# Five of 26 denominator passes of a graph attention replaced by accumulating transfers and one pass of ones

**Profile.** One profiled execution on the slowest core, in us unless ns is written; L12 is line 12 of the kernel. 1 busy time (PEld: TensorE's weight loads), 2 busy tenths in 40 slices (PEclk: granted clock), 3 DMA queues, 4 the chain that ended last, 5 costly groups with the idle time before them and its releaser, 6 DMA issues.

```text
span 2423.5 us, 43105 instructions
## 1 busy us (share of the span) xinstructions
PE 2369.8 (98%) x18673; PEld 1479.7 (61%) x18673; DVE 1835.4 (76%) x2246; ACT 650.4 (27%) x1804; POOL 98.2 (4%) x142
## 2 busy tenths in 40 slices
PE   8998999999999999899999999999999999999998
PEld 6665699999999984433333333333333444587786
DVE  6888488889899989799999999999999711111322
ACT  4666511222223332160100000222210311233333
POOL 0000000000000000000000000000000210000000
PEclk9999999999999999999999999999999999999999
DMA  8999410110101113200100001111220533111221
GB/s 251 315 317 287 130 33 19 36 39 29 40 32 39 42 60 100 96 16 23 28 25 22 23 23 40 55 62 62 74 73 17 177 143 91 57 52 52 73 84 61
DMA packets 148992, 193.65 MB, mean 80 GB/s; under 512 B 83984, under 2 KB 86472, under 8 KB 148419
## 3 DMA queue, kind: packets, MB, share of 16 engines
q1 hardware_dynamic: 118819, 151.30, 20.6%
q10 hardware_dynamic: 25824, 25.96, 3.4%
q0 software_dynamic: 4160, 13.63, 1.5%
HBM read 131.65 MB, written 48.13 MB: 74 GB/s over the span
## 4 chain that ended last, share of the span: by engine, by line
PE 55%; DVE 1%; DMA 1%; issue 0%; ACT 0%; POOL 0%; ACTq 0%; SPq 0%; POOLq 0%; DVEq 0%; PEldq 0%
PE a_acc L1413 36%; PE a_acc L1468 9%; PE a_acc L1455 4%; PE a_pz L1468 3%; PE a_pz L1438 3%; PE a_acc L1428 0%; DVE a_st L1348 0%; DMA l_zres<-z 0%; DMA out_dram<-l_zres 0%; DVE a_wgt L1345 0%; DMA hbuf<-x 0%; DVE l_zres L1375 0%; DVE shared L1378 0%; DVE l_st L1381 0%; DVE a_wgt L1321 0%
## 5 line engine op out<-in xcount | busy, mean ns | idle before, releaser
L1413 PE MATMUL a_acc<-a_wgt,hbuf 128*32 128x416 f32 x9984 | 874.1, 513 | 5.4 <-DVE a_wgt L1321 5.4
L1413 PEld LDWEIGHTS a_acc<-a_wgt,hbuf 128*32 128x32 f32 x9984 | 300.0, 110 | 579.6 <-issue 573.4
L1085 PE MATMUL a_acc<-hbuf,a_wgt 128*128 128x129 f32 x5408 | 605.8, 275 | 2.0 <-DVE a_wgt L1052 2.0
L1085 PEld LDWEIGHTS a_acc<-hbuf,a_wgt 128*128 128x128 f32 x5408 | 605.6, 192 | 2.4 <-DVE a_wgt L1052 2.4
L1052 DVE SCALAR_TENSOR_TENSOR a_wgt<-shared,f_qj,adjT 128x512 f32<-128x512 f32 (+1 forms) x728 | 505.5, 711 | 60.1 <-PE a_acc L1085 6.0
L1321 DVE SCALAR_TENSOR_TENSOR a_wgt<-shared,f_qj,adjT 128x1664 f32<-128x1664 f32 x208 | 400.5, 1945 | 17.6 <-PE a_acc L1413 1.5
L1321 DVE SCALAR_TENSOR_TENSOR a_wgt<-a_rho_b,f_qj,adjT 128x1664 f32<-128x1664 f32 x208 | 400.3, 1944 | 17.2 <-PE a_acc L1413 1.7
L1468 PE MATMUL a_acc<-l_parts,l_cols 128*128 128x512 f32 x1040 | 256.7, 396 | 4.7 <-DVE shared L1375 1.8
L1468 PEld LDWEIGHTS a_acc<-l_parts,l_cols 128*128 128x128 f32 x1040 | 195.5, 189 | 54.2 <-issue 4.1
L1375 DVE SCALAR_TENSOR_TENSOR l_zres<-a_acc,l_rdeg,l_zres 128x512 f32<-128x512 f32 x10 | 7.5, 751 | 213.5 <-PEq L1472 205.1
L1586 ACT CAST l_cols<-adjT 128x512 fp32r<-128x512 uint8 (+1 forms) x208 | 112.2, 541 | 207.3 <-PE a_acc L1468 108.7
(11 more groups left out here) (198 smaller groups left out, 1560.4 us busy)
## 6 DMA issues: line engine op xcount, KB each, us to landing
shared<-in_adj_dram SPq DMA_DIRECT2D x25, 556.0 KB
l_rest<-in_adj_dram SPq DMA_DIRECT2D x25, 556.0 KB
l_rest<-in_adj_dram SPq DMA_DIRECT2D x25, 551.5 KB
shared<-x SPq DMA_DIRECT2D x39, 256.0 KB, 2.7
x<-l_x POOLq DMA_DIRECT2D x26, 256.0 KB, 4.0
a_xin<-x ACTq DMA_DIRECT2D x26, 256.0 KB, 2.7
x<-a_xin ACTq DMA_DIRECT2D x26, 256.0 KB, 2.0
p_xin<-x SPq DMA_DIRECT2D x26, 256.0 KB, 2.7
```

Of the source, the lines that this page charges most:

```text
L1085: last = nc.tensor.matmul(bank[m][:, (i - i0) * (d + 1):(i - i0 + 1) * (d + 1)], wgt[n % W][:, i * P:(i + 1) * P], h[:, j, head, :], start ...
L1413: last = nc.tensor.matmul(acc[u % 2][k][32 * g:32 * g + 32, :].rearrange("p (t c) -> p t c", c=32), weights[k], streams[:, :, 32 * g:32 * ...
```

**Timings so far.**

- time, median of 3 runs: 2421.03 us (2418.46 to 2424.09)
- profiled execution, its time: 2425.3 us
- profiled execution, span: 2423.5 us
- TensorE matmul busy (PE): 2369.8 us (98%)
- VectorE busy (DVE): 1835.4 us (76%)
- ScalarE busy (ACT): 650.4 us (27%)
- GpSimd busy (POOL): 98.2 us (4%)
- matmuls of layer 2's sums, L1413: 874.1 us busy, 36% of the chain that ended last

**Task.**

```python
def _L2_gnn_ref(h, adj_mat, W_lin, attn_w):
    g = (h @ W_lin.T).reshape(n, N_HEADS, N_HIDDEN)
    a_l, a_r = (attn_w[:N_HIDDEN], attn_w[N_HIDDEN:])
    el = jnp.einsum('nhd,d->nh', g, a_l)
    er = jnp.einsum('nhd,d->nh', g, a_r)
    e = el[:, None, :] + er[None, :, :]
    e = jnp.where(e >= 0, e, NEG_SLOPE * e)
    mask = (adj_mat == 0)[:, :, None]
    e = jnp.where(mask, -jnp.inf, e)
    a = jax.nn.softmax(e, axis=1)
    attn_res = jnp.einsum('ijh,jhf->ihf', a, g)
    return attn_res.reshape(n, N_HEADS * N_HIDDEN)
```

**Patch.** In rounds 1 to 15 the denominators of the source tiles 1, 5, 9, 13 and 17 are no longer summed by TensorE's third pass. ScalarE multiplies the block of weights by `Bj`: for tile 1 straight into the buffer `den_sum`, for the other four into `scaled`, and GpSimd issues a transfer that adds `scaled` to `den_sum`. The next product into `scaled` waits for that transfer. At the round's last tile TensorE waits for the four transfers and runs one pass with a block of ones over `den_sum`. The ring of weights has three buffers in place of four (the fourth is `scaled`), and VectorE takes the buffer of a summed tile again only when ScalarE has read it as well. `den_sum` lies in the buffer of `w_nb`, which is loaded after the last round. ScalarE's scaling of the heads is spread over the rounds, and the normalising of a round comes after the third product of the next. The diff, with the changed signatures left out:

```diff
@@ -1139,8 +1139,9 @@
     FD = HT * P
     G = 4
     C = HT * 32
-    W = 4
+    W = 3
     U = 2 * H
+    SUMMED = [1, 5, 9, 13, 17]
     with ExitStack() as ctx:
         first = ctx.enter_context(ExitStack())
 
@@ -1150,7 +1151,8 @@
         def sem(name):
             return ctx.enter_context(nc.semaphore("a2_" + name))
         turned = sb("turned", [P, 3, HT, 32])
-        wgt = sb("wgt", [P, W, FD])
+        wgt = sb("wgt", [P, W + 1, FD])
+        scaled = wgt[:, W, :]
         rho_b = [shared, sb("rho_b1", [P, FD])]
         normed = sb("normed", [P, HT, d])
         rden = sb("rden", [P, HT])
@@ -1185,6 +1187,8 @@
         z_in, z_out, xT_out = ([sem(f"{n}{i}") for i in range(2)] for n in ("z_in", "z_out", "xT_out"))
         z_t = scr["z"].rearrange("(t p) c -> t p c", p=P)
         w_nb = first.enter_context(nc.sbuf_tensor("a2_w_nb", [P, K, D], F32, side="right"))
+        den_sum = w_nb[:].rearrange("p k c -> p (k c)")[:, 0:FD]
+        scaled_ready, added = sem("scaled_ready"), sem("added")
         xT2 = [shared[:, i * D:(i + 1) * D].rearrange("p (k c) -> p k c", c=P) for i in range(2)]
         p_y = acc_banks[1][1:3]
         w_nb_in = sem("w_nb_in")
@@ -1215,6 +1219,13 @@
         att_t = scr["att"].rearrange("(t p) c -> t p c", p=P)
         att_p = scr["att"].rearrange("(t p) c -> p t c", p=P)
 
+        def summed(u, j):
+            return u >= 1 and j in SUMMED
+
+        def scaled_count(n):
+            u, j = n // T, n % T
+            return len(SUMMED) * (u - 1) + SUMMED.index(j) + 1
+
         def first_half_tiles(u):
             return range(min(3 * (u - H - 1), HT), min(3 * (u - H), HT)) if u > H else range(0)
         block = ctx.enter_context(nc.Block())
@@ -1240,7 +1251,6 @@
                         sp.wait_ge(ln_out[b], 16 * ((HT + 1 - b) // 2))
                     sp.dma_start(w_self[:], scr["fold"][0]).then_inc(consts_in, 16)
                     sp.dma_start(bias, scr["bias"][1]).then_inc(consts_in, 16)
-                    sp.dma_start(w_nb[:], scr["fold"][1]).then_inc(w_nb_in, 16)
                 if u >= H + 2:
                     sp.wait_ge(w_used, T * (u - 1))
                     sp.dma_start(h[:, HT:T, u - H - 2, 0:d], x2_p[:, HT:T, (u - H - 2) * d:(u - H - 1) * d]).then_inc(x_in, 16)
@@ -1250,6 +1260,7 @@
             for head in (H - 2, H - 1):
                 sp.wait_ge(w_used, T * (H + head + 1))
                 sp.dma_start(h[:, HT:T, head, 0:d], x2_p[:, HT:T, head * d:(head + 1) * d]).then_inc(x_in, 16)
+            sp.dma_start(w_nb[:], scr["fold"][1]).then_inc(w_nb_in, 16)
             for t in range(2, T + 2):
                 if t < HT:
                     sp.wait_ge(px_done, t - 1)
@@ -1318,6 +1329,8 @@
                     n = T * u + j
                     if n >= W:
                         dve.wait_ge(w_used, n - W + 1)
+                        if summed((n - W) // T, (n - W) % T):
+                            dve.wait_ge(scaled_ready, scaled_count(n - W))
                     nc.vector.scalar_tensor_tensor(
                         out=wgt[:, n % W, :], in0=rho_b[u % 2][:], scalar=F.qj[:, j, head:head + 1],
                         in1=adjT[:, j // 2, half * FD:(half + 1) * FD, j % 2], op0=ALU.max, op1=ALU.mult).then_inc(w_ready, 1)
@@ -1408,7 +1421,15 @@
                     pe.wait_ge(w_ready, n + 1)
                     streams = wgt[:, n % W, :].rearrange("p (t c) -> p t c", c=P)
                     weights = [h[:, j, head, 0:32], h[:, j, head, 32:64], h[:, j, head, d:d + 1].to_broadcast([P, 32])]
-                    for k in range(3):
+                    if j == T - 1 and u >= 1:
+                        pe.wait_ge(added, 16 * (len(SUMMED) - 1) * u)
+                        sums = den_sum.rearrange("p (t c) -> p t c", c=P)
+                        for g in range(G):
+                            nc.tensor.matmul(
+                                acc[u % 2][2][32 * g:32 * g + 32, :].rearrange("p (t c) -> p t c", c=32),
+                                ones[:, 0:32], sums[:, :, 32 * g:32 * g + 32], start=False, stop=False,
+                                skip_group_check=True)
+                    for k in range(2 if summed(u, j) else 3):
                         for g in range(G):
                             last = nc.tensor.matmul(
                                 acc[u % 2][k][32 * g:32 * g + 32, :].rearrange("p (t c) -> p t c", c=32),
@@ -1474,9 +1495,27 @@
         @block.gpsimd
         def _(pool):
             pool.wait_ge(const_ready, 1)
-            for k in range(HT):
+
+            def add_scaled(u, i):
+                n = (len(SUMMED) - 1) * (u - 1) + i
+                pool.wait_ge(scaled_ready, scaled_count(T * u + SUMMED[i]))
+                if i > 1:
+                    pool.wait_ge(added, 16 * (n - 1))
+                pool.dma_start(den_sum, scaled, accum_op=ALU.add).then_inc(added, 16)
+
+            def root(k):
                 pool.wait_ge(var_ready, k + 1)
                 nc.gpsimd.tensor_tensor(rstd[:], var[:], mhalf[:], ALU.pow).then_inc(rstd_ready, 1)
+
+            for u in range(1, U):
+                tiles = list(first_half_tiles(u))
+                for i in range(1, 4):
+                    add_scaled(u, i)
+                for k in tiles[0:1]:
+                    root(k)
+                add_scaled(u, 4)
+                for k in tiles[1:]:
+                    root(k)
 
             def store_z(t):
                 pool.wait_ge(z_ready, t + 1)
@@ -1502,11 +1541,25 @@
         @block.scalar
         def _(act):
             act.wait_ge(const_ready, 1)
-            for head in range(1, H):
-                for j in range(T):
+
+            def scale_head(head, lo, hi):
+                for j in range(lo, hi):
                     last = nc.scalar.activation(h[:, j, head, :], h[:, j, head, :], ACT.Copy,
                                                 scale=F.Bj[:, j, head:head + 1])
-                last.then_inc(hB_ready, 1)
+                if hi == T:
+                    last.then_inc(hB_ready, 1)
+
+            def scale_weights(u, i):
+                j, head = SUMMED[i], u % H
+                n = T * u + j
+                act.wait_ge(w_ready, n + 1)
+                if i == 0:
+                    if u >= 2:
+                        act.wait_ge(w_used, T * u)
+                elif (u, i) != (1, 1):
+                    act.wait_ge(added, 16 * ((len(SUMMED) - 1) * (u - 1) + i - 1))
+                nc.scalar.activation(den_sum if i == 0 else scaled, wgt[:, n % W, :], ACT.Copy,
+                                     scale=F.Bj[:, j, head:head + 1]).then_inc(scaled_ready, 1)
 
             def normalise(u):
                 half, head = u // H, u % H
@@ -1549,13 +1602,21 @@
                     act.wait_ge(xT_out[t % 2], 16 * (t // 2))
                 nc.scalar.copy(xT[t % 2].rearrange("p k c -> p (k c)"), p_x[t % 2][:]).then_inc(xT_ready, 1)
 
-            for u in range(U):
-                if u == U - 1:
-                    turned_x(0)
-                    turned_x(1)
-                normalise(u)
-                for k in first_half_tiles(u + 1):
-                    norm(k)
+            scale_head(1, 0, T)
+            for u in range(1, U):
+                tiles = list(first_half_tiles(u))
+                cuts = [0, 6, 13, 13, 19, T]
+                for i in range(len(SUMMED)):
+                    scale_weights(u, i)
+                    if u + 1 < H and cuts[i + 1] > cuts[i]:
+                        scale_head(u + 1, cuts[i], cuts[i + 1])
+                    if i == 2:
+                        normalise(u - 1)
+                    for k in tiles[0:1] if i == 3 else tiles[1:] if i == 4 else []:
+                        norm(k)
+            turned_x(0)
+            turned_x(1)
+            normalise(U - 1)
             for k in range(HT):
                 act.wait_ge(tail_rstd, k + 1)
                 nc.scalar.activation(shift_b[:, k:k + 1], nm_b[:, k:k + 1], ACT.Identity,
```

More of the change, by code:

```diff
@@ L1131, in _, with last_layers_block @@
                 fold.folded(act, f)
-def last_layers_block(nc, out, scr, ident, adjT, h, padrow, degree, shared, F, held):
+def last_layers_block(nc, out, scr, ident, ones, adjT, h, padrow, degree, shared, F, held):
     H, d = 8, 64
@@ L1625, in build @@
             c4.close()
-            last_layers_block(nc, out, scr, ident, adjT, h2, padrow, degree, shared, F2, c2)
+            last_layers_block(nc, out, scr, ident, ones, adjT, h2, padrow, degree, shared, F2, c2)
 _INS = ['x', 'adj', 'L0_gnn_w_self', 'L0_gnn_w_neigh', 'L1_gnn_W', 'L1_gnn_a', 'L2_gnn_W_lin', 'L2_gnn_attn_w',
```

**Predicted.** TensorE was taken to bound the kernel: 60 fewer passes save 42 us, less some 6 us for the three-buffer ring and later weight load, giving likeliest 2385 us, between 2377 and 2432 us 8 times in 10.

**Outcome.** The edit saved 0.68% of the run time.

The kernel takes 2405.11 us (median of 5 runs, 2401.17 to 2407.18) against 2419.22 us before in the same runs: a ratio of 0.9932, 95% interval 0.9921 to 0.9943. It is faster by 14 us; 36 us were forecast.

What follows compares the result with a forecast made beforehand.

Steps and rivals of the forecast that it cites:

- nearly all of the 42 us can be had: Eight-head sums: 60 fewer TensorE passes save 42 us, nearly all realised because VectorE's work per round stays just under TensorE's.
- The loop that was feared: Serial product, accumulating transfer, next product: 7 to 9 us a turn expected; at 12 us, 2499 us; slower overall 0.23.
- The shorter ring: Three weight buffers leave VectorE less lead around the transposes; some 6 us taken off, together with the second weight matrix's later load.
- VectorE just under TensorE: Per round, VectorE needs 49.9 us, about 1.8 us more in five rounds with residual sums, against TensorE's 51.8 us.

**Why the forecast had the sign right and the size wrong.**

The main cause of the result is that TensorE set the pace of the eight-head sums and 60 of its 1248 passes went away, at 0.70 us each. The sums run in 16 rounds, one for each half of the targets and each head, numbered from 0. Where nothing else interfered the whole 2.8 us of a round arrived: with four weight buffers in place of three, rounds 2 to 8 took 51.68 us, against 54.47 us before. The forecast of 36 us came down to 14 us in the medians, and to 19.5 us in the sums of the profiled executions. Rounds 2 to 15 took 746.1 us after the change, where 14 rounds of 51.68 us are 723.5 us. The missing 22.6 us divide so:

| lost in rounds 2 to 15 | us | how it is known |
|---|---|---|
| rounds 9 and 13 above an undisturbed round (58.11 and 57.71 against 52.17) | 11.5 | 8.9 of it with the root left out (53.61 and 53.25); the rest open |
| 14 times 0.49 (52.17 against 51.68), ring of three | 6.9 | four buffers: 51.68 in rounds 2 to 8; taken over for rounds 9 to 15 |
| rounds 10 to 12, 0.74 each | 2.2 | not removed without the root; VectorE then busy for 52.3 of 52.91 |
| rounds 6, 8 and 14: 0.33, 0.69 and 1.02 | 2.0 | read as late products; four buffers hide the first two |

**The step that failed** is "nearly all of the 42 us can be had": the sum compared VectorE's work with TensorE's and held a round for as long as the longer of the two. It left out that ScalarE, which now feeds the loop, also runs the first half's layer norm in rounds 9 to 13, and in it waits for GpSimd's inverse root. A root of 128 numbers took 1.89 us before the change and up to 7.58 us after it.

- Round 13. VectorE made eight weight blocks in a row without a pause, 1.87 us each, where in the kernel before it paused again after two to four blocks behind a residual sum; the root passed over the meetings of the blocks and got through when VectorE stopped. ScalarE's product stood behind the root in program order, VectorE soon needed the buffer which that product reads, and so the circle opened only when VectorE ran out of buffers. With three gaps of VectorE in that round alone, the root took 2.14 us and the round 53.26 us in place of 57.65 us. The Trainium skill states the contention ("SBUF — State Buffer", "Who interferes with whom": a VectorE instruction with two SBUF inputs contends with a GpSimd instruction that reads SBUF), and this trace agrees: the 7.58 us root ended 0.44 us after VectorE's run of blocks. The lack of a pause alone does not explain it: in the kernel before, 5 of the 13 roots got in between two blocks 1.86 us apart and took 1.9 us, and what decides there stays open.
- Round 9. The change made transfers the first thing that GpSimd does in this part of the kernel, so the configuration instruction of its first root moved from 1024.5 us, ahead of all rounds, to 1526.4 us, in the middle of round 9, and the root began 6.4 us after its input was there. With one root run early, round 9 took 53.13 us in place of 58.12 us. The Trainium skill ("GPSIMD Engine Reference", section "Instruction dispatch") says that the first call of a freshly loaded kernel pays about 6 us; this trace agrees: the root began 8.10 us after the issue of the transfer ahead of it, and 1.81 us after it with the early root, 6.3 us less.
- Together: with the root left out the two rounds took 8.9 us less and the kernel 2394.34 us, against 2401.84 us for the same kernel with it. The forecast for that run was 11 us; the two rounds stopped at 53.61 and 53.25 us, and why not at 52.17 us was not isolated.

**The loop that was feared** cost little. The accumulating transfer of 832 KB landed in 6.3 us in the median (5 to 7 us were estimated), a product took 1.68 us (1.9 us estimated), and a turn of some 8 to 9 us stood against 8 us between summed tiles. The products that came late cost about 2 us in all.

**The shorter ring** was sized somewhat low: 6 us were taken off for it together with the later weight load. The ring cost about 6.9 us, and the stretch behind the sums became 2.0 us longer, where TensorE waited 3.43 us for a tile issued behind 1024 KB of weights; that this load is the reason was not tried by itself.

**VectorE just under TensorE** was wrong in the rounds with residual sums: rounds 10 to 12 took 52.9 us and not 51.8 us, with or without the root. The forecast put VectorE's work there at 51.7 us, with 1.84 us for a block. Blocks without a pause start 1.86 us apart, and with the root left out VectorE was busy for 52.3 us of round 11's 52.91 us, more than the 51.68 us of TensorE's passes: there VectorE, not TensorE, set the pace. No run left the residual sums out.

**What to carry to other kernels.**

When the bound engine gets faster, ask what its old pace left open for others: in the kernel before, the second-busiest engine soon paused again and a third engine's small operation took 1.9 us every time; in the faster kernel it took up to 7.6 us. A small operation on the way of an engine that feeds a ring should be looked up at its shortest in the trace, and where it usually takes longer than that, whoever holds it up will matter more after the change. Also place the first use of a slow-starting unit ahead of the loop on purpose, and see that a reordering does not move it in.

**What the runs showed of the hardware.**

- Making VectorE wait made the kernel's round shorter: three waits for its own result took 4.4 us off round 13 (57.65 to 53.26 us).
- GpSimd's inverse root of 128 numbers took 0.55 us at its shortest, 1.86 to 1.89 us beside VectorE's blocks in the kernel before, and 7.4 to 7.6 us at its longest beside four blocks that follow each other 1.86 us apart. In both traces it ended 0.41 to 0.46 us after some instruction of VectorE.
- An accumulating transfer of 832 KB within SBUF landed in 6.3 us (median; 6.0 to 12.2), and its issue held GpSimd for 0.86 us. Four of them in a round did not slow TensorE: with four weight buffers, 74 passes took 51.68 us, 0.698 us each, where 78 had taken 54.47 us before, 0.698 us each.
